# Four layers on eight cores: one change of many parts to a kernel with a written order

## Chip, cores and metric

The kernel runs on all 8 cores of one Trainium2 chip. Each core computes by itself: nothing is exchanged between them. The time is device microseconds of the slowest core. Two timed runs of the kernel before took 307.66 and 308.67 us (median 308.16); the profiled execution took 301.27 us.

## The reference

The input is x, 4 batches of 1024 tokens of width 128. Four layers follow, each as `x = x + layernorm(layer(layernorm(x)))`, where layernorm takes off the mean and divides by the deviation.

```python
# 1 attention without softmax, 16 heads of width 8, a running sum over tokens
q = elu(x Wq + bq) + 1;  k = elu(x Wk + bk) + 1;  v = x Wv + bv
o = q . cumsum(k (x) v);  y = o Wo + bo
# 2 experts: 16 of width 64, the 2 best by softmax score, and one shared
h = u * silu(g);  y = sum_e weight_e * (h_e W2_e) + shared
# 3 state model: 256 channels, 16 states each
x = silu(conv4(rmsnorm(x) in_w));  delta = softplus(x Wd1 Wd2 + b)
h = exp(delta A) h + delta x B;  y = (sum_n C_n h_n + D x) * silu(skip)
# 4 experts: 8 of width 341, the 2 best, weights by softmax of the two
```

## The kernel before, in words

A core takes half a batch as its own 512 tokens and the half before it (zeros for the first half), 1024 tokens in 8 tiles of 128, in two groups of four. Layers 1 and 2 are computed for both groups; from layer 3 on only the second group's result is wanted, and the first one gives the state at its start. X stays in on-chip memory throughout, with the tokens on the partitions.

Nothing is scheduled by a compiler. `ORDER` (lines 94 to 239) is a list for each engine, written out by hand or by a planner, of steps such as `('kv', 3)`; every engine works its own list through from top to bottom, and a step begins with waits on semaphores. A step that waits holds everything behind it on its engine. The DMAs are all issued by SP, in the order of lines 483 to 509.

Layer 1, tile by tile: VectorE's statistics (line 957) and POOL's deviation and shift (lines 523 to 572), ScalarE normalises (683), TensorE transposes, ScalarE copies (690), TensorE projects to q, k and v in PSUM bank 1 (1389), ScalarE makes the negative part, the values and the exponential (711 to 721), VectorE the features (1028). POOL multiplies k and v out to 1024 columns (`kv`, 585), TensorE sums them over the tokens with a triangle of ones into banks 3 and 4 (`sums`, 1342), VectorE multiplies by q (`query`, 1035) and adds up each group of eight (1048). What the tiles before contribute comes from a masked state (1043) times q (1372), in bank 6; VectorE adds both parts (line 1057), TensorE transposes the sum (1363), ScalarE copies it (702) and TensorE projects it to bank 7 (1398).

The end of a layer (`end`, lines 964 to 995) works on `ys`, which ScalarE has copied from PSUM (725, 781): statistics of it, POOL's reciprocal deviation `rsy` (527), VectorE's subtraction of the mean (980), `X = ys * rsy + X` (986), then the statistics of the new X. VectorE normalises X for the expert layers (1142).

Layers 2 and 4: `block` is six products for the gate and the up part of 128 hidden columns (1407, 1408, 1411), ScalarE's `silu` (767), VectorE's product (1161) and weighing by the routing row (1170), and `down` (1484). The weights are split in two parts by ScalarE and POOL (737, 648).

Layer 3: for the first group a gather of the entry state. For each of 16 states, ScalarE makes a power of the decay (882), POOL weighs it with the input (617) and VectorE multiplies by row B from PSUM and sums (1256). For the four states in `SUMMED` the power goes to PSUM, and VectorE weighs the row itself (1267), without POOL. Beside it the second group is prepared: four tap products (1552), silu, `dbc` (1559), softplus (836 to 854, 1208 to 1227). Then 16 scans of two halves (1282), each with a decay of ScalarE and an input of POOL (629), outputs (1291 or POOL's 640), and their sum on TensorE (1589).

## Time and profile before

| | us |
|---|---|
| median of two runs | 308.16 |
| profiled execution | 301.27 |
| its span on the slowest core (5) | 299.2 |
| spans of the other cores | 291.8 to 297.7 |
| TensorE busy | 244.1 (82%) |
| VectorE busy | 221.2 (74%) |
| ScalarE busy | 148.0 (49%) |
| POOL busy | 144.3 (48%) |

The busy shares are means over parts with different limits. The profile times one execution on the slowest core; a row names the engine, the line of the kernel and the operation, and the idle time before it with the instruction whose end released it. PE is TensorE, PEld its weight load, DVE VectorE, ACT ScalarE, SPq the queue of SP.

### The profile page before, as it was taken

The numbers are of one execution on the slowest core, as the hardware profiler recorded it, in microseconds if no ns is written. First come the engines' busy times: TensorE is split into PE (matmuls) and PEld (weight loads), VectorE is DVE, ScalarE is ACT, GpSimd is POOL, SyncE is SP. The second block draws the span as 40 slices with busy tenths as digits, with TensorE's granted clock in tenths as the row PEclk, the third lists the DMA queues.
The fourth block names the chain that finished last, engine by engine and source line by source line (L and its number), as shares of the span: only waits on it lengthen the run. The fifth ranks groups of instructions, "written<-read, shape, count | busy, mean of one in ns | idle before, by whom it ended". The sixth has DMA issues, their size and how long they took to land.

```text
span 299.2 us, 3166 instructions; the slowest of 8 cores (291.8 to 299.2 us)
## 1 busy us (share of the span) xinstructions
PE 244.1 (82%) x813; PEld 131.5 (44%) x813; DVE 221.2 (74%) x499; ACT 148.0 (49%) x299; POOL 144.3 (48%) x130
## 2 busy tenths in 40 slices
PE   3779986989999999698653459698779899999990
PEld 1335544565756534243211224344235575676640
DVE  4318998798878877936979898999957576536544
ACT  1445632446535574299796667656510362443310
POOL 2186966021203001678866798988971520522202
PEclk9979997799999999979655558979999999999997
DMA  4950000000000006000000000000000002222101
GB/s 114 244 170 0 4 0 1 0 0 3 0 0 2 0 1 216 22 2 0 0 0 0 1 0 1 0 0 0 0 0 2 1 0 81 80 79 79 28 0 35
DMA packets 6455, 8.73 MB, mean 29 GB/s; under 512 B 2147, under 2 KB 5027, under 8 KB 6438
## 3 DMA queue, kind: packets, MB, share of 16 engines
q1 hardware_dynamic: 6438, 8.53, 9.9%
q8 instruction: 7, 0.11, 0.2%
q14 instruction: 10, 0.08, 0.1%
HBM read 8.27 MB, written 0.26 MB: 29 GB/s over the span
## 4 chain that ended last, share of the span: by engine, by line
PE 55%; DVE 22%; issue 7%; ACT 6%; POOL 5%; DMA 3%; SPq 1%; POOLq 0%; DVEq 0%; ACTq 0%
PE PS L1484 12%; DVE mh L1282 7%; PE PS L1407 6%; PE PS L1411 5%; PE PS L1408 5%; PE PS L1589 5%; PE PS L1342 5%; PE PS L1552 3%; DMA X<-in_x 3%; PE PS L1468 2%; DVE mdB L1256 2%; ACT mpow L882 2%; DVE X L986 1%; PE PS L1579 1%; DVE bny L971 1%
## 5 line engine op out<-in xcount | busy, mean ns | idle before, releaser
L1579 PE MATMUL PS<-mparts,pickr 128*128 128x512 f32 x48 | 26.2, 622 | 22.9 <-DVE mdB L1256 14.2
L767 ACT ACTIVATE silu<-PS 128x512 f32<-128x512 f32 x40 | 23.5, 596 | 38.4 <-PE PS L1411 37.4
L629 POOL TENSOR_TENSOR mdB<-mdx,ys 128x1024 f32<-128x1024 f32 x16 | 37.5, 2355 | 5.2 <-DVE mdx L1235 2.1
L1282 DVE TENSOR_TENSOR_SCAN mh<-PS,entry,mdB 128x512 f32<-128x512 f32 x32 | 38.5, 1264 | 1.3 <-POOL mdB L629 1.3
L1484 PE MATMUL PS<-hidden,raw 128*128 128x512 f32 x80 | 38.5, 595 | 0.0
L1407 PE MATMUL PS<-z,wsplit 128*128 128x512 f32 x80 | 38.4, 480 | 0.0
L648 POOL TENSOR_TENSOR wsplit<-raw,wsplit 128x256 fp32r<-128x256 f32 x31 | 22.1, 732 | 32.9 <-ACT wsplit L737 32.9
L1161 DVE TENSOR_TENSOR hidden<-PS,silu 128x512 f32<-128x512 f32 x40 | 27.0, 684 | 11.7 <-PE PS L1411 4.9
L1589 PE MATMUL PS<-mP,ident 128*128 128x512 f32 x64 | 32.3, 639 | 3.6 <-DVE mP L1291 3.5
L1170 DVE TENSOR_TENSOR hidden<-PS,hidden 128x512 f32<-128x512 f32 x38 | 25.4, 686 | 11.9 <-PE PS L1468 11.8
L525 POOL TENSOR_TENSOR vx<-mvy,eps 128x4 f32<-128x4 f32 (+1 forms) x8 | 1.6, 197 | 66.7 <-DVE mvy L975 66.7
L617 POOL TENSOR_TENSOR mdB<-mpow,mdx 128x1024 f32<-128x1024 f32 x12 | 28.1, 2357 | 9.2 <-ACT mpow L882 9.1
L1411 PE MATMUL PS<-z,wsplit 128*128 128x512 f32 x80 | 31.6, 395 | 0.0
L1408 PE MATMUL PS<-z,wsplit 128*128 128x512 f32 x80 | 31.6, 395 | 0.0
L894 ACT ACTIVATE PS<-mdl,aneg 128x512 f32<-128x512 f32 x32 | 21.8, 690 | 13.8 <-DVE mh L1282 13.7
L1256 DVE SCALAR_TENSOR_TENSOR mdB<-PS,mdB 128x512 f32<-128x512 f32 x32 | 20.5, 687 | 9.6 <-POOL mdB L617 6.0
L1579 PEld LDWEIGHTS PS<-mparts,pickr 128*128 128x128 f32 x48 | 10.8, 234 | 37.6 <-DVE mdB L1256 19.3
L1331 PE MATMUL PS<-onesb 128*128 128x512 bf16 x93 | 22.6, 398 | 5.4 <-DMA carry<-in_carry 5.2
L1589 PEld LDWEIGHTS PS<-mP,ident 128*128 128x128 f32 x64 | 12.6, 203 | 19.1 <-issue 11.6
L1342 PE MATMUL PS<-akv,tri 128*128 128x512 f32 x32 | 19.0, 723 | 1.6 <-POOL akv L585 1.6
L1484 PEld LDWEIGHTS PS<-hidden,raw 128*128 128x128 f32 x80 | 14.9, 191 | 10.5 <-issue 7.7
L1407 PEld LDWEIGHTS PS<-z,wsplit 128*128 128x128 f32 x80 | 15.3, 191 | 7.4 <-issue 3.7
(185 smaller groups left out, 451.1 us busy)
## 6 DMA issues: line engine op xcount, KB each, us to landing
raw<-in_wm SPq DMA_DIRECT2D x10, 576.0 KB, 4.8
X<-in_x SPq DMA_DIRECT2D x2, 256.0 KB, 5.7
wtaps<-in_taps_wide SPq DMA_DIRECT2D x1, 512.0 KB, 4.1
out_x<-X SPq DMA_DIRECT2D x2, 128.0 KB, 1.9
wqkv<-in_wqkv SPq DMA_DIRECT2D x1, 192.0 KB, 4.4
raw<-in_wm SPq DMA_DIRECT2D x1, 192.0 KB, 2.4
wskip<-in_wskip SPq DMA_DIRECT2D x1, 128.0 KB, 3.9
win<-in_win SPq DMA_DIRECT2D x1, 128.0 KB, 3.8
```

The lines of the kernel that those rows point to most:

```text
L617: pool.tensor_tensor(mdB[:, n % 3], mpow[:, j % DECAYS], mdx[:, 0], ALU.mult)\
L629: pool.tensor_tensor(mdB[:, kk % 3], mdx[:, 1], mBs[n % 2].rearrange("p (o t) -> p o t", o=1).to_broadcast([P, 2, GW]), ALU.mult).then_inc ...
L1161: dve.tensor_tensor(buf["hidden"][:, kk % HIDDEN, :], bank(M_UP[kk % 2]), buf["silu"][:, kk % 2, :], ALU.mult)\
L1256: dve.scalar_tensor_tensor(mdB[:, n % 3, h, :], bank(S_POWER[h] if n in SUMMED else S_B[n % 2]), 1.0, mdB[:, n % 3, h, :], ALU.mult, ALU.m ...
L1282: dve.tensor_tensor_scan(mh[:, n % 3, h, :], bank(S_DEC[h]), mdB[:, kk % 3, h, :], entry[:, h, n:n + 1], ALU.mult, ALU.add).then_inc(MAM[" ...
L1342: r = mm(bank(3 + c), tri[:, :], akv[:, i % 2, 512 * c:512 * c + 512], start=True, stop=True)
L1407: mm(dst, w[0], x[:, 0], start=start, stop=False)
L1408: mm(dst, w[1], x[:, 0], start=False, stop=False)
L1411: return mm(dst, w[0], x[:, 1], start=False, stop=stop)
L1484: mm(bank(M_SUM), raw[:, s, b, 2, :], buf["hidden"][:, kk % HIDDEN, :], start=(k == 0), stop=(k == B - 1))\
L1579: return mm(bank(k), pickr[:, j:j + 1].to_broadcast([P, P]), mparts[:, g, :], start=True, stop=True)
L1589: r = mm(bank(S_SUM[h]), ident[:, :], mP[:, weighed_slot(n), h, :], start=False, stop=(n == ADDED[-1]))
```

## The change

Eleven things are done; the order of all four engines is written anew with them.

```diff
# 1 first tile of X alone; order of the first DMAs
+        LOADS = (range(0, 1), range(1, GT), range(GT, TILES))
             tokens(0)
-            consts(0)
-            consts(1)
             sp.wait_ge(dve_const, 1)
             for row in BIAS_ROWS:
                 ...
+            consts(0)
+            tokens(1)
+            consts(1)
             consts(2)
-            tokens(1)
+            tokens(2)
# 2 second bank for the projection
+        def qkv_bank(i):
+            return 2 if i in (1, 3, 5) else 1
-                if due(i):
-                    pe.wait_ge(ATT["qT_copied"], i)
+                if due(i - 1):
+                    pe.wait_ge(ATT["qT_copied"], max(j for j in range(i) if qkv_bank(j) == qkv_bank(i)) + 1)
# 3 attention output summed (and transposed) in PSUM
             def transpose_output(i):
-                pe.wait_ge(ATT["o_ready"], i + 1)
-                ...
-                pe.transpose(bank(0, P), ao[:, i % 2, :], ident[:, :])
+                q, o = i % 2, bank(6, P)
                 if due(i):
                     pe.wait_ge(ATT["oT_copied"], i)
+                    pe.wait_ge(ATT["qT_copied"], i + 1)
+                    pe.wait_ge(ATT["state_masked"], i)
+                    mm(o, asm[:, q, :], aqT[:, q, :], start=True, stop=False)
+                pe.wait_ge(ATT["o_ready"], i + 1)
+                mm(o, ao[:, q, :], ident[:, :], start=(i == 0), stop=True).then_inc(ATT["o_transposed"], 1)
             def output(i):
-                    dve.tensor_tensor(ao[:, q, :], bank(6, P), ared[:, :], ALU.add).then_inc(ATT["o_ready"], 1)
+                dve.tensor_reduce(ao[:, q, :], aprod[:, :].rearrange("p (c d) -> p c d", d=HD), AX_X, ALU.add)
# 4 centring on ScalarE, statistics from PSUM
             def attention_result(g):
                 act.wait_ge(ATT["y_ready"], GT * (g + 1))
-                act.activation(ys(ATTN, g), bank_tiles(7), ACT.Copy)
+                act.wait_ge(ep[ATTN], EP * g + 3)
+                for t in range(GT):
+                    r = act.activation(ys(ATTN, g)[:, t, :], bank_tiles(7)[:, t, :], ACT.Identity,
+                                       bias=mvn[:, ATTN, GT * g + t:GT * g + t + 1])
             def end(st, u, part):
-                    dve.wait_ge(ys_ok[st], u + 1)
+                    if st == ATTN:
+                        dve.wait_ge(ATT["y_ready"], GT * (u + 1))
+                        y = bank_tiles(7)
...
-                    for t in n:
-                        r = dve.tensor_scalar(y[:, t % GT, :], y[:, t % GT, :], mvy[:, t % GT, 0:1], None, ALU.subtract)
+                    dve.tensor_scalar(mvn[:, st, n.start:n.stop], mvy[:, a:a + len(n), 0], -1.0, None, ALU.mult)
# moe_result does the same; the state model's result is centred in place by
# center_scan on ScalarE (two tiles a unit)
# 5 normalising on ScalarE
+            def moe_normalize(m, u):
+                act.wait_ge(f["ln_shift"], u + 1)
+                act.wait_ge(x_ready[st], u + 1)
+                for t in tiles(st, u):
+                    r = act.activation(zm[:, t % GT, :], X[:, t, :], ACT.Identity, bias=mln[:, m, t:t + 1],
+                                       scale=RS[st][:, t:t + 1])
             def moe_prep(m, g, part):   # VectorE
-                    for t in tiles(st, u):
-                        r = dve.tensor_scalar(zm[:, t % GT, :], X[:, t, :], MV[st][:, t, 0:1], ...)
+                    dve.scalar_tensor_tensor(mln[:, m, n], MV[st][:, n, 0], -1.0, RS[st][:, n], ALU.mult, ALU.mult)
# 6 softplus by halves, on ScalarE (parts 8, 9) and VectorE (parts 9 to 11)
-                    act.wait_ge(MAM["abs_ready"], 2 * g + 2)
-                    act.activation(mab[:, :, :], mab[:, :, :], ACT.Exp, scale=-1.0)
+                        act.wait_ge(MAM["abs_ready"], 2 * g + h + 1)
+                        act.activation(mab[:, h, :], mab[:, h, :], ACT.Exp, scale=-1.0)
# 7 states summed from PSUM
-SUMMED = (4, 7, 10, 13)
+SUMMED = (0, 3, 6, 9)
# 8 the taps of the second group in two steps
-        ... ('sprep', 1, 1), ('B', 0, 0), ('B', 0, 1), ('sprep', 1, 3), ('B', 0, 2), ('skip',),
+        ... ('sprep', 1, 1), ('sprep', 1, 3), ('B', 0, 2), ('sprep', 1, 4), ('B', 0, 3), ('skip',),
# 9 on POOL: kv 0 before the last shift; the carry product early; 'taps' later
-        ('shift', 1), ('kv', 0), ('kv', 1), ...
+        ('kv', 0), ('shift', 2), ('kv', 1), ...
-        ('scales', 0), ('sprep', 0, 1), ('deviation', 1, 1, 0), ('scales', 1), ('residual',), ('sprep', 1, 1),
+        ('scales', 0), ('sprep', 0, 1), ('sprep', 1, 1), ('deviation', 1, 1, 0), ('scales', 1), ('residual',),
# 10 on ScalarE and VectorE, in the attention and before the gather
-        act: ('normalize', 7), ('oT', 3), ('qT', 5), ('result', 0), ('features', 6), ('qT', 6), ('zT', 7),
+        act: ('qT', 4), ('result', 0), ('normalize', 7), ('zT', 7), ('features', 6), ('split', 0, 8),
-        dve: ('query', 4), ('mask', 4), ('end', 0, 0, 0), ('feature', 6), ('output_row', 4), ('query', 5),
+        dve: ('query', 4), ('end', 0, 0, 0), ('mask', 3), ('output_row', 4), ('end', 0, 0, 1), ('feature', 6),
-        dve: ('suffix',), ('gather', 0), ('gather', 1), ('gather', 2), ('weigh_row', 4), ('gather', 3),
+        dve: ('suffix',), ('weigh_row', 0), ('gather', 0), ('gather', 1), ('gather', 2), ('weigh_row', 3),
# 11 on TensorE before the running sums of tile 5
-        pe: ('state', 4), ('qkv', 6), ('zT', 7), ('sums', 5)
+        pe: ('qkv', 6), ('oT', 4), ('zT', 7), ('state', 4), ('sums', 5)
```

The mask is kept in two buffers, state and output part of the attention are separate steps on TensorE, and a constant power is computed once on POOL at the start. The transposed output leaves bank 0 for bank 6.

## Rows read from the trace of the kernel before

**Rows 1.** Spans of the cores: us from first to last instruction, granted clock.

```profile
core 5: 299.2 us, clock 0.902
...
core 7: 291.8 us, clock 0.927
```

**Rows 2.** Busy time by stretch: length, busy us per engine (instructions), clock, DMA, GB/s.

```profile
24.00:38.00 14.00, 14.00 (x65) 8.43 (x64) 12.36 (x19) 9.33 (x33) 12.06 (x9) 1.00 0.01 2
38.00:55.30 17.30, 13.29 (x47) 7.60 (x46) 15.04 (x49) 6.06 (x18) 9.03 (x9) 0.82 0.00 0
60.00:115.00 55.00, 52.80 (x200) 30.86 (x200) 45.72 (x131) 29.39 (x57) 7.90 (x15) 1.00 0.01 2
126.70:167.30 40.60, 25.21 (x43) 9.74 (x43) 30.16 (x74) 34.91 (x55) 29.27 (x14) 0.68 0.00 0
168.60:221.20 52.60, 40.36 (x91) 18.22 (x89) 50.86 (x43) 32.40 (x56) 47.33 (x23) 0.84 0.00 0
```

**Rows 3.** Chain of waits, 0 to 66 us: start, duration, what.

```profile
1.76 0.42 SPq L472
...
5.23 7.98 DMA X<-in_x
...
16.39 1.91 POOL akv L585
...
23.61 1.83 PE PS L1342 x4
...
25.76 0.25 PE PS L1372 x2
```

**Rows 4.** Timeline, 40 to 56 us: start, duration, instruction, [idle before <- releaser].

```profile
42.41 0.46 PE L1372 MATMUL PS<-asm,aqT 128*128 128x128 f32 x2 [1.21 <-DVE ao L1057]
...
47.24 0.33 PE L1363 MATMUL PS<-ident,ao 128*128 128x128 f32 x1 [1.52 <-DVE ao L1057]
...
52.59 3.64 PE L1342 MATMUL PS<-akv,tri 128*128 128x512 f32 x4
...
55.37 1.10 PE L1407 MATMUL PS<-z,wsplit 128*128 128x512 f32 x1
```

**Rows 5.** Groups of VectorE, 16 to 60 us: busy, mean ns, idle before.

```profile
L1057 DVE TENSOR_TENSOR ao<-PS,ared 128x128 f32<-128x128 f32 x7 | 2.0, 291 | 0.5 <-DVE ared L1048 0.3
...
L1142 DVE TENSOR_SCALAR zm<-X,MV,RS 128x128 f32<-128x128 f32 x4 | 1.1, 342 | 0.0
```

**Rows 6.** Timeline, 115 to 128 us.

```profile
115.30 0.60 ACT L781 ACTIVATE ys<-PS 128x512 f32<-128x512 f32 x1 [0.75 <-PE PS L1402]
...
117.57 1.06 POOL L527 TENSOR_TENSOR rsy<-vx,mhalf 128x4 f32<-128x4 f32 x1
...
119.21 1.13 DVE L986 SCALAR_TENSOR_TENSOR X<-ys,rsy,X 128x128 f32<-128x128 f32 x4
...
126.89 0.69 ACT L800 ACTIVATE mxn<-PS,nw 128x512 f32<-128x512 f32 x1 [1.41 <-POOL mxn L607]
```

**Rows 7.** Timeline, 128 to 137 us.

```profile
131.32 0.69 DVE L1256 SCALAR_TENSOR_TENSOR mdB<-PS,mdB 128x512 f32<-128x512 f32 x1 [4.67 <-POOL mdB L617]
...
136.80 0.69 DVE L1256 SCALAR_TENSOR_TENSOR mdB<-PS,mdB 128x512 f32<-128x512 f32 x1 [1.85 <-PE PS L1579]
```

**Rows 8.** Groups, 123 to 168 us: busy, mean ns, idle before.

```profile
L882 ACT ACTIVATE mpow<-mlate,aneg 128x512 f32<-128x512 f32 x24 | 15.6, 708 | 0.0
...
L1267 DVE TENSOR_TENSOR mdB<-PS,mdx 128x1024 f32<-128x1024 f32 x4 | 4.9, 1221 | 0.9 <-issue 0.9
```

**Rows 9.** ScalarE's lines 785 and 716: ns least/median/most, first and last start.

```profile
L785 ACT ACTIVATE zs<-X,mr x8: 477/480/496, 95.8 to 125.0; 128x128 f32<-128x128 f32 x8
...
L716 ACT ACTIVATE av<-PS,carry x4: 361/361/361, 11.1 to 27.4; 128x128 f32<-128x128 f32 x4
```

**Rows 10.** Timeline, 234 to 293 us.

```profile
234.99 0.60 DVE L1142 TENSOR_SCALAR zm<-X,MV,RS 128x128 f32<-128x128 f32 x2 [0.40 <-POOL RS L527]
...
291.59 0.66 ACT L781 ACTIVATE ys<-PS 128x256 f32<-128x256 f32 x2 [0.25 <-PE PS L1402]
```

More of the change, by code:

```diff
@@ new lines @@
+        ('silu', 1, 1, 12), ('split', 1, 15), ('split', 1, 16), ('silu', 1, 1, 13), ('silu', 1, 1, 14),
+        ('silu', 1, 1, 15), ('silu', 1, 1, 16), ('split', 1, 17), ('split', 1, 18), ('split', 1, 19),
+        ('silu', 1, 1, 17), ('silu', 1, 1, 18), ('split', 1, 20), ('split', 1, 21), ('silu', 1, 1, 19),
+        ('silu', 1, 1, 20), ('silu', 1, 1, 21), ('sum', 1, 0), ('sum', 1, 1), ('moe_result', 1, 0),
+        ('moe_result', 1, 1)],
+    'dve': [
+        ('shift', 2), ('feature', 0), ('mask', 0), ('feature', 1), ('query', 0), ('output_row', 0), ('feature', 2),
+        ('query', 1), ('output_row', 1), ('feature', 3), ('mask', 1), ('query', 2), ('mask', 2), ('feature', 4),
+        ('output_row', 2), ('query', 3), ('output_row', 3), ('feature', 5), ('query', 4), ('end', 0, 0, 0),
+        ('mask', 3), ('output_row', 4), ('end', 0, 0, 1), ('feature', 6), ('mask', 4), ('query', 5), ('feature', 7),
+        ('prep', 0, 0, 0), ('mask', 5), ('output_row', 5), ('query', 6), ('output_row', 6), ('prep', 0, 0, 1),
+        ('mask', 6), ('route', 0, 0, 'total'), ('route', 0, 0, 'inverse'), ('route', 0, 0, 'score'),
+        ('route', 0, 0, 'largest 0'), ('route', 0, 0, 'equal 0'), ('route', 0, 0, 'ranked 0'),
+        ('route', 0, 0, 'highest 0'), ('query', 7), ('route', 0, 0, 'first 0'), ('route', 0, 0, 'others'),
+        ('output_row', 7), ('route', 0, 0, 'largest 1'), ('route', 0, 0, 'equal 1'), ('route', 0, 0, 'ranked 1'),
+        ('product', 0, 0, 0), ('route', 0, 0, 'highest 1'), ('product', 0, 0, 1), ('route', 0, 0, 'first 1'),
+        ('route', 0, 0, 'both'), ('route', 0, 0, 'weight'), ('route', 0, 0, 'part 0'), ('route', 0, 0, 'rest 0'),
@@ L148 @@
+        ('route', 0, 1, 'highest 1'), ('route', 0, 1, 'first 1'), ('route', 0, 1, 'both'), ('route', 0, 1, 'weight'),
         ('route', 0, 1, 'part 0'), ('route', 0, 1, 'rest 0'), ('route', 0, 1, 'part 1'), ('route', 0, 1, 'rest 1'),
[L149 to L151 removed]
+        ('route', 0, 1, 'part 2'), ('end', 1, 0, 0), ('product', 0, 1, 0), ('weigh', 0, 1, 0), ('product', 0, 1, 1),
@@ L161 @@
-        ('scan', 13), ('output', 13), ('scan', 14), ('scan', 15), ('output', 15), ('gate', 0), ('gate', 1), ('out', 0),
-        ('end', 2, 0, 0), ('out', 1), ('end', 2, 0, 1), ('end', 2, 1, 0), ('end', 2, 1, 1), ('prep', 1, 0, 0),
-        ('prep', 1, 1, 0), ('prep', 1, 1, 1), ('route', 1, 1, 'equal, ranked'), ('route', 1, 1, 'highest 0'),
-        ('route', 1, 1, 'first 0'), ('route', 1, 1, 'others'), ('route', 1, 1, 'largest 1'),
-        ('route', 1, 1, 'equal 1'), ('route', 1, 1, 'ranked 1'), ('route', 1, 1, 'highest 1'),
@@ new lines @@
+        ('output', 3), ('output', 4), ('scan', 5), ('scan', 6), ('scan', 7), ('output', 6), ('output', 7), ('scan', 8),
+        ('scan', 9), ('scan', 10), ('output', 9), ('output', 10), ('scan', 11), ('scan', 12), ('scan', 13),
+        ('output', 12), ('output', 13), ('scan', 14), ('scan', 15), ('output', 15), ('gate', 0), ('gate', 1),
+        ('out', 0), ('end', 2, 0, 0), ('out', 1), ('end', 2, 0, 1), ('end', 2, 1, 0), ('end', 2, 1, 1),
+        ('prep', 1, 0, 0), ('prep', 1, 1, 0), ('prep', 1, 1, 1), ('route', 1, 1, 'equal, ranked'),
@@ new lines @@
+        ('route', 1, 1, 'highest 0'), ('route', 1, 1, 'first 0'), ('route', 1, 1, 'others'),
+        ('route', 1, 1, 'largest 1'), ('route', 1, 1, 'equal 1'), ('route', 1, 1, 'ranked 1'),
+        ('route', 1, 1, 'highest 1'), ('route', 1, 1, 'first 1'), ('route', 1, 1, 'both'), ('route', 1, 1, 'chosen'),
+        ('product', 1, 1, 0), ('route', 1, 1, 'total'), ('route', 1, 1, 'inverse'), ('route', 1, 1, 'weight'),
+        ('product', 1, 1, 1), ('route', 1, 1, 'part 0'), ('route', 1, 1, 'rest 0'), ('route', 1, 1, 'part 1'),
```

452 lines of the change are left out of this document (232 added, 220 removed), and 18 rows, old and new, of the table ORDER.

## The prediction

> **What bounds it now.** I read the spans of the cores first. Core 5 is the slowest, 299.2 us, core 7 the fastest, 291.8 [rows 1]; the time of the kernel is the slowest core's. The profiled execution took 301.27 us, 2.1 over its span, and the median of the other two runs is 308.16, that is 6.9 above it. I make the sum against the profiled execution and take the same difference from the median.
>
> Then busy time by stretch [rows 2], which cuts the kernel into parts with different limits. In the middle of the attention (24 to 38 us) TensorE is busy all 14.0 us. From 38 to 55.3 it is not (13.3 of 17.3), its clock is 0.82, and VectorE is busy 15.0. In the first expert layer TensorE has 52.8 of 55.0 us. In the gather of the state model (126.7 to 167.3) no engine is full, but ScalarE has 34.9, VectorE 30.2 and POOL 29.3 of 40.6 us. In the scan VectorE has 50.9 of 52.6. What an edit is worth depends on which stretch it stands in.
>
> **Part by part, start.** The first row of the chain that matters is the load of the second half of X: issued at 5.23, landed 7.98 later; `kv` 0 on POOL began at 16.39 because the shift of that half stood ahead of it [rows 3]. The change puts `kv` 0 ahead of the last shift on POOL, but VectorE still does the statistics of that half before feature 0, and the load is issued one DMA (0.47 us) and one wait later. On core 5 there are 3.2 us from the landing (13.21) to `kv` 0; statistics and feature alone need about 1.8 of them, so 1.4 are won on POOL and 0.9 lost in the queue, +0.5. On a core whose half landed early the carry and the identity, on which TensorE's first wait stands, are issued behind a wait and three bias rows instead of ahead of them, at 0.42 us an issue [rows 3] up to 1.6 us later: -1.6. I take 0; the ends are +0.5 and -1.6.
>
> **Attention.** Between 24 and 38 us nothing can be won: TensorE is full, and the second projection bank lets `qkv` start earlier on an engine that has no room. The output sum costs there instead: the transposition of `ao`, one pass, becomes a product of two, and two passes took 0.25 us [rows 3], so 8 x 0.12 = 1.0 us more. The gain is behind 38 us. TensorE idled 17.3 - 13.3 = 4.0 us [rows 2], of which 1.21 and 1.52 waited directly for the add of line 1057 [rows 4], and that add is gone (0.29 us each [rows 5]). The four normalisings of line 1142 (4 x 0.34 [rows 5]) and the first four subtractions of line 980 also leave VectorE here. After the idle gap the clock was low, and four passes of `tri` took 3.64 us [rows 4] where they take 1.83 at full clock [rows 3]: 1.8 more. The ceiling is therefore 4.0 + 1.8 + 0.5 - 1.0 = +5.3. The normalising comes back on the path of the first expert transposition as four ACTIVATEs of 0.48 [rows 9], 1.9 for 1.4: -0.5. The floor is -1.6 - 1.0 - 0.5 = -3.1, nothing recovered. I take +3.2: all of the idle time that names line 1057 (2.7), the clock (1.8), less 1.0 and 0.5, and with 0.2 for the bank where ScalarE's copy of the query was late. It is nearer the ceiling because two of the waits name an instruction that disappears. What is late next is VectorE: the product and its reduction still alternate with the running sums through banks 3 and 4.
>
> **First expert layer.** TensorE's idle time is 2.2 us [rows 2]. VectorE gives away another four normalisings (1.4 us) and the subtractions of line 980; ScalarE gets them, and four centrings in place of each copy, ahead of a `silu` for which TensorE waits in the end. Ceiling +2.2; floor -1.7 (a copy of 0.60 [rows 6] becomes 1.44 in front of a `silu`, twice). VectorE is the fuller of the two (45.7 us against 29.4), so I take half of the ceiling, +1.1.
>
> **Its end.** The copy to `ys` (0.60) no longer stands before the statistics, which read PSUM: +0.6. The update of X began at 119.21, though `rsy` was done at 118.63 [rows 6], so VectorE's own queue held it 0.6 longer. Now ScalarE's four centrings gate it. The nearest row reads PSUM with a pointer scale, 0.361 each [rows 9]: 4 x 0.36 = 1.44, beside 1.3 of POOL. Of the 1.2 I keep 1.0. Further on ScalarE's `mxn` waited 1.41 us, the last of it for POOL's carry product (line 607), which stood behind the residual's scale [rows 6]; that step moves ahead on POOL, and of the 1.41 some 0.66 are the transpositions: +0.7. By the Trainium skill's page "ScalarE: Activation LUTs", section "Rules for kernel authors", an ACTIVATE with a pointer bias has about 0.3 us fixed and 0.83 ns per element; that would be 0.41 for each centring, an estimate, 1.64 for four, and the update of X 0.2 us later at each such place. The row has 0.36 and decides.
>
> **Gather.** VectorE waited 4.67 us before its first gather, for POOL's first product, and 1.85 us before its third for a row broadcast that TensorE had queued behind eight tap products [rows 7]. With states 0, 3, 6, 9 as the ones summed from PSUM, the weighing of row 0 (1.22 [rows 8]) and gather 0 (two halves of 0.69 that overlap a little, 1.3) stand in the first wait, 2.5 together; POOL's first product in turn waits for a second power, two halves of 0.71 [rows 8] that overlap a little, 1.3 us later. The taps in two steps win 1.0 of the 1.85. Softplus by halves lets VectorE begin half an exponential earlier, but VectorE has gathers to do meanwhile, so I count nothing; if those run out it is worth some 0.6. Sum for end and gather: 1.0 + 0.7 + 2.5 - 1.3 + 1.0 = +3.9. The ceiling is ScalarE's load: 40.6 - 34.9 = 5.7 [rows 2], and 1.7 before it, +7.4. The floor is 0.
>
> **Scan.** VectorE has 1.7 us of room in 52.6 [rows 2]; 0, with +-1. One split moves between POOL's inputs there and hides behind VectorE.
>
> **Second expert layer.** At its entry each unit's normalising (0.60 for two on VectorE [rows 10]) becomes a small product and two ACTIVATEs of 0.48: -0.5 for the last unit, and -0.1 for the centring of the state model's result: -0.6 (ends -1.1 and 0). TensorE is full afterwards, 0 with +-1. At the end the first of the two copies at 291.59, 0.66 for both [rows 10], no longer stands before the statistics: +0.4 with its handover.
>
> **Sum.** 0 + 3.2 + 1.1 + 3.9 + 0 - 0.6 + 0.4 = 8.0. That gives 293.3 for an execution like the profiled one and 300.2 against the median.
>
> **Rivals.**
> First, the gather gives nothing back. ScalarE, VectorE and POOL are within 6 us of each other there, and a step taken off one waits for the next. For it: 34.9 of 40.6. Then 8.0 - 3.2 = 4.8, 303.4 us. Chance 0.18.
> Second, the attention gives nothing back, because VectorE (15.0 of 17.3) keeps the order and the start is later on most cores. Then 8.0 - 4.2 = 3.8, 304.4. The second bank then does nothing at all. Chance 0.13.
> Third, both reach their ceilings: 5.3 + 1.1 + 7.4 - 0.6 + 0.4 = 13.6, 294.6. Chance 0.13. For it speaks core 7, which kept its clock and ended 7.4 us before core 5 [rows 1].
> Fourth, slower. Place: TensorE before `sums` 5. In the new order it must transpose tile 7 first; ScalarE normalises tile 7 only after `result` 0, and that now waits for VectorE's end step behind query 4. From the end of query 4: 1.3 of statistics, 1.44 of centrings, 0.49, and a transposition, 3.4 us, of which TensorE can fill about 1.3. If that idle 2.1 drops the clock as the gap at 47.24 did, some 10 us of work up to the first block runs at 1.2 GHz, 8 us more after what was idle anyway, and the attention's 3.2 is lost: 308.16 - 4.8 + 8 = 311.4. It decides from the point at which the clock between sums 5 and the first block stays under 0.7. Against it: before, a similar gap cost only until the next sums were done. Chance 0.08.
>
> **Numbers.** The forecast has 0.48, with a range of its own from 296.5 to 304. About 2% (6.2 us) is what a measurement of this kernel tells from no change, so faster means below 302.0. Of the forecast's 0.48 I put 0.33 below that, of the third all 0.13, of the first 0.05, of the second 0.02: 0.53. Slower than 314.3 needs the fourth and bad luck besides, or something I don't see: 0.07. Within 2%: 0.40. The range goes from 293 (most of the third) to 306.5 (the upper ends of the first two) and leaves out the fourth.
>
> **What would show it.** Right: `kv` 0 starts right after feature 0; the first 1407 product at about 51 instead of 55.37 [rows 4], with the low clock before it gone; the update of X at the layer's end 1 us after the transpositions less than before; the first gather without a wait of 4.7 us; the first scan some 8 us earlier than 168.6. Wrong: idle time of TensorE with ScalarE's line 683 or the new centring named before sums 5; the gather still over 39 us long; `silu` waiting behind centrings; a carry that lands after 6 us.

## The result, and the profile after

The changed kernel took 298.62 us, median of 11 executions (289.82 to 301.21), the kernel before beside it 308.27 (302.44 to 309.54, 10 executions). The ratio of the executions that were compared is 0.9433, 95% interval 0.935 to 0.9517: faster, by 5.7%. I had forecast 300.2 against 308.16, 2.6%.

In most executions of the kernel before some pairs of cores have a lower TensorE clock and a span some 11 us longer, and the 0.9433 sets these against executions of the changed kernel that have none; with no such core on either side it is 299.1 us (median of 16 executions, 297.6 to 303.3) against 290.7 (7 executions, 289.8 to 293.6), 8.4 us or 2.8%, and the totals and stages below are read so.

Spans by core of the changed kernel's profiled execution, us and granted clock; cores 2 and 3 are such a pair, 0, 1, 6 and 7 are not:

```profile
core 0: 285.4 us, clock 0.926
core 1: 284.5 us, clock 0.930
core 2: 296.2 us, clock 0.855
core 3: 297.1 us, clock 0.860
...
core 7: 284.5 us, clock 0.925
```

Against [rows 1] the quickest core went from 291.8 to 284.5. Now busy time by stretch on core 7 of the changed kernel, in the columns of [rows 2] (length, busy time of TensorE, its weight loads, VectorE, ScalarE, POOL, clock, DMA, GB/s):

```profile
24.00:38.00 14.00, 12.48 (x60) 7.76 (x58) 12.11 (x33) 8.55 (x31) 10.36 (x10) 1.00 0.01 2
38.00:50.30 12.30, 10.47 (x51) 6.73 (x50) 9.46 (x23) 7.28 (x28) 7.72 (x7) 1.00 0.00 1
60.00:100.00 40.00, 39.92 (x150) 24.02 (x150) 31.76 (x90) 21.44 (x40) 7.74 (x13) 1.00 0.00 1
117.60:156.70 39.10, 25.33 (x47) 11.15 (x46) 30.36 (x77) 34.75 (x58) 30.99 (x14) 0.69 0.00 1
156.70:211.80 55.10, 42.86 (x104) 19.72 (x104) 50.72 (x45) 32.19 (x56) 51.47 (x28) 0.88 0.00 0
```

To be seen: behind 38 us the clock is 1.00 where [rows 2] has 0.82; in the first expert layer TensorE has 39.92 of 40 us; in the gather the busy times are those of [rows 2] (ScalarE 34.75, VectorE 30.36) but for 1.7 us more on POOL, and the stretch is shorter by idle time.

The timeline of TensorE in the attention, same core:

```profile
38.44 0.33 PE L1409 MATMUL PS<-ident,aphi 128*128 128x128 f32 x1 [0.25 <-DVE aphi L1086]
41.39 1.98 PE L1397 MATMUL PS<-akv,tri 128*128 128x512 f32 x4 [0.97 <-POOL akv L601]
45.28 1.04 PE L1488 MATMUL PS<-wg,zf 128*128 128x16 f32 x8 [0.49 <-ACT z L769]
46.17 1.96 PE L1397 MATMUL PS<-akv,tri 128*128 128x512 f32 x4
48.66 0.47 PE L1458 MATMUL PS<-z,wsplit 128*128 128x512 f32 x1
```

The longest gap is 0.97 us and names POOL's key-value product; the two gaps of [rows 4] that named the add are gone, the last sums took 1.96 us and not 3.64, and the first expert block starts at 48.66 (55.37 in [rows 4]; the kernel before has 49.2 to 55.3 over its eight cores).

The end of the first expert layer and the head of the gather, same core:

```profile
105.94 0.88 DVE L1024 BATCH_NORM_STATS2 bny<-PS 128x6 f32<-128x128 f32 x4
...
107.54 1.14 ACT L815 ACTIVATE ys<-PS,mvn 128x128 f32<-128x128 f32 x4 [1.41 <-DVE mvn L1033]
107.59 1.33 POOL L537 TENSOR_TENSOR rsy<-vx,mhalf 128x4 f32<-128x4 f32 x1
...
108.96 1.14 DVE L1042 SCALAR_TENSOR_TENSOR X<-ys,rsy,X 128x128 f32<-128x128 f32 x4 [0.30 <-POOL rsy L537]
...
115.99 0.69 ACT L844 ACTIVATE mxn<-PS,nw 128x512 f32<-128x512 f32 x1 [0.75 <-PE PS L1453]
116.33 1.19 DVE L1322 TENSOR_TENSOR mdB<-PS,mdx 128x1024 f32<-128x1024 f32 x1
...
117.56 0.69 DVE L1311 SCALAR_TENSOR_TENSOR mdB<-PS,mdB 128x512 f32<-128x512 f32 x1
...
121.66 0.69 DVE L1311 SCALAR_TENSOR_TENSOR mdB<-PS,mdB 128x512 f32<-128x512 f32 x1 [2.78 <-POOL mdB L633]
```

From the end of the transpositions to the update of X it is 3.0 us (105.94 to 108.96), 3.9 before (115.30 to 119.21 [rows 6]). `mxn` waits 0.75 us for a transposition, not 1.41 for POOL. The weighing of row 0 (116.33) and gather 0 (117.56) stand where VectorE waited 4.67 us [rows 7]; 2.78 of waiting is left.

**By stage.** Each number is a median over cores, us, between the same instructions in both kernels: the mean start of the first running sums; from there to the first expert block; to the first tap product; to the first scan; to the state model's output product; to the last down product. The first two lines are two executions of the kernel before, the next two are of the changed one; the others are the experiments.

```
                start  attention  layer 1  gather  scan  layer 2
before           16.2    35.3      72.3     40.9   56.6   64.0
before_again     15.9    35.2      72.6     40.9   56.2   64.0
after            15.8    33.1      68.2     39.0   55.4   64.6
after_again      16.1    33.2      68.1     39.0   55.6   64.7
no_attn          16.1    35.6      75.4     38.9   55.2   64.6
no_ssm           16.6    33.2      71.2     41.1   56.2   65.4
on_vector        16.6    42.1      74.8     39.4   55.8   64.1
late_sum         15.7    33.2      68.1     45.8   56.4   65.6
late_carry       16.6    33.2      68.8     39.0   55.8   64.7
one_bank         16.7    39.4      68.1     39.0   55.3   64.7
moved_only       16.0    33.8      68.1     39.0   56.7   64.7
extra_step       15.8    34.6      68.5     39.0   55.6   64.4
norm_vec         16.3    37.8      69.1     39.0   55.6   64.0
center_vec       16.0    34.6      72.2     39.0   58.8   65.8
end_order        15.9    33.1      70.5     39.0   55.5   64.6
soft_whole       16.4    33.2      68.6     39.4   55.7   64.4
second_back      15.8    33.2      68.1     39.0   55.4   64.0
two_loads        15.1    33.5      68.2     39.0   56.3   64.8
carry_first      15.2    33.2      68.1     39.0   55.4   64.7
both             14.8    33.5      68.2     38.9   55.2   64.2
```

Within the changed kernel attention, first layer and gather repeat to 0.1 us or so over nearly all cores and both executions; that is what makes single edits readable here. In other kernels the attention does not repeat so well: one execution of the kernel before has 32.6 to 36.9 over its cores, norm_vec 35.1 to 40.5, and the granted clock goes with it (below). The scan's column scatters by 0.5, and in some cores by 3 us (its end meets a low clock or not), so I read nothing under 1 us from it. From before to after: 0, 2.1, 4.3, 1.9, 0.9, -0.6, and 0.5 behind the last down product: 9.1 us.

### The profile page after: what moved, and what is told of

Same layout as the page of the kernel before. It is cut to its first block, busy times and chain, and to the rows that moved or that the text cites. A ratio compares the mean times of both kernels' runs of the same rounds, so it can differ in the third digit from the quotient of the medians.

```text
span 297.4 us, 3223 instructions; the slowest of 8 cores (284.5 to 297.4 us)
## 1 busy us (share of the span) xinstructions
PE 253.6 (85%) x821; PEld 139.7 (47%) x821; DVE 213.3 (72%) x472; ACT 155.9 (52%) x332; POOL 145.5 (49%) x135
## 4 chain that ended last, share of the span: by engine, by line
PE 64%; DVE 11%; ACT 9%; POOL 6%; issue 5%; DMA 2%; SPq 1%; POOLq 0%; DVEq 0%; ACTq 0%
PE PS L1536 11%; PE PS L1646 11%; PE PS L1458 6%; PE PS L1459 6%; PE PS L1462 6%; PE PS L1397 4%; PE PS L1386 3%; ACT mpow L927 3%; PE PS L1636 3%; PE PS L1520 2%; DMA X<-in_x 2%; POOL mdB L633 2%; DVE mh L1337 2%; DVE X L1042 1%; PE PS L1453 1%
## 5 line engine op out<-in xcount | busy, mean ns | idle before, releaser
L1636 PE MATMUL PS<-mparts,pickr 128*128 128x512 f32 x48 | 29.0, 681 | 21.2 <-DVE mdB L1311 13.9
L1536 PE MATMUL PS<-hidden,raw 128*128 128x512 f32 x80 | 41.5, 642 | 0.0
L1458 PE MATMUL PS<-z,wsplit 128*128 128x512 f32 x80 | 39.2, 489 | 0.0
L1214 DVE TENSOR_TENSOR hidden<-PS,silu 128x512 f32<-128x512 f32 x40 | 27.1, 685 | 16.7 <-PE PS L1462 10.6
L1646 PE MATMUL PS<-mP,ident 128*128 128x512 f32 x64 | 37.6, 734 | 1.3 <-DVE mP L1346 1.1
L1459 PE MATMUL PS<-z,wsplit 128*128 128x512 f32 x80 | 33.3, 416 | 0.0
L1462 PE MATMUL PS<-z,wsplit 128*128 128x512 f32 x80 | 33.3, 416 | 0.0
L939 ACT ACTIVATE PS<-mdl,aneg 128x512 f32<-128x512 f32 x32 | 21.8, 690 | 16.7 <-DVE mh L1337 16.6
L1636 PEld LDWEIGHTS PS<-mparts,pickr 128*128 128x128 f32 x48 | 11.6, 249 | 38.6 <-DVE mdB L1311 17.9
L1386 PE MATMUL PS<-onesb 128*128 128x512 bf16 x93 | 24.4, 423 | 5.2 <-DMA carry<-in_carry 5.2
L1646 PEld LDWEIGHTS PS<-mP,ident 128*128 128x128 f32 x64 | 14.7, 233 | 18.8 <-issue 14.4
L1536 PEld LDWEIGHTS PS<-hidden,raw 128*128 128x128 f32 x80 | 16.1, 205 | 13.5 <-issue 9.0
L1458 PEld LDWEIGHTS PS<-z,wsplit 128*128 128x128 f32 x80 | 16.5, 206 | 7.4 <-issue 4.1
L601 POOL TENSOR_TENSOR akv<-aphi,av 128x1024 f32<-128x1024 f32 x8 | 15.6, 1949 | 7.8 <-DVE aphi L1086 7.8
```

The lines of the kernel that those rows point to most:

```text
L1214: dve.tensor_tensor(buf["hidden"][:, kk % HIDDEN, :], bank(M_UP[kk % 2]), buf["silu"][:, kk % 2, :], ALU.mult)\
L1386: mm(bank(k), onesb[:, :], onesb[:, :].rearrange("p (o t) -> p o t", o=1).to_broadcast([P, 4, P]), start=True, stop=True)
L1458: mm(dst, w[0], x[:, 0], start=start, stop=False)
L1459: mm(dst, w[1], x[:, 0], start=False, stop=False)
L1462: return mm(dst, w[0], x[:, 1], start=False, stop=stop)
L1536: mm(bank(M_SUM), raw[:, s, b, 2, :], buf["hidden"][:, kk % HIDDEN, :], start=(k == 0), stop=(k == B - 1))\
```

## The experiments

**Both kernels again.** No edit.

> The kernel before, unchanged, to learn how its executions stand to its profiled one. Theory A: the profiled execution (301.27 us, all cores at a granted clock of 0.90 to 0.93) is what this kernel takes when all cores keep that clock, and the 308 of most others holds pairs of cores at about 0.855 whose spans are some 7 to 10 us longer than those of the rest; then executions with all cores at 0.89 or more end at 300 to 303. Theory B: 308 is what it takes with all cores at 0.89 or more, and the profiled execution was a lucky one; then there are executions of 306 to 309 with every core at 0.89 or more.

> The changed kernel, unchanged, beside the kernel before. Theory A: with all cores at 0.91 or more it ends at 289.8 to 293.6, which is 8 to 12 us under the kernel before in the same condition (ratio 0.960 to 0.975), and the rest of the 0.943 is a comparison of unlike executions. Theory B: the ratio is 0.943 in like condition too, 17 us.

Measured: the kernel before 300.84 us in the one of six executions whose cores all have a clock of 0.89 or more (spans 290.3 to 298.7); the other five 307.9 to 309.0, each with one to three pairs of cores at 0.83 to 0.85 and spans of 305 to 307. The changed kernel 290.15, 290.48 and 293.12 in the like condition. In a later study, on another chip, all eleven executions of the kernel before have no such core, and take 297.6 to 301.1. Theory A, but for its lower bound of 300. Where the time of such a core lies, by the busy time by stretch of two cores of one execution of the kernel before, core 0 and core 3:

```profile
60.00:115.00 55.00, 52.77 (x195) 29.54 (x195) 44.38 (x127) 28.95 (x55) 9.15 (x17) 1.00 0.08 28
222.80:240.00 17.20, 17.20 (x78) 11.14 (x79) 11.53 (x50) 4.13 (x9) 5.06 (x10) 0.81 0.01 1
240.00:260.00 20.00, 20.00 (x68) 13.25 (x67) 10.85 (x22) 7.15 (x17) 4.63 (x7) 0.81 0.21 60
260.00:280.00 20.00, 20.00 (x63) 12.80 (x63) 9.60 (x16) 6.90 (x16) 5.85 (x9) 0.81 0.19 59
```

```profile
240.00:260.00 20.00, 20.00 (x72) 12.42 (x72) 11.99 (x19) 6.75 (x15) 5.97 (x9) 1.00 0.24 67
```

TensorE is full in both; core 0 has 0.81 of the clock through the whole second expert layer (72.6 us, core 3 63.9), and had 1.00 in the first. It is at 0.81 already in the gather (0.99 from 128 to 132 us, 0.81 from 132 to 138). No edit of either kernel bears on it.

**The gather.** The state model's part undone as a whole, then one edit of it at a time.

```
-SUMMED = (0, 3, 6, 9)
+SUMMED = (4, 7, 10, 13)
```

> The changed kernel with the state model's part undone: states 4, 7, 10, 13 summed from PSUM instead of 0, 3, 6, 9, softplus over both halves at once, the taps in one step, the carry product of POOL behind the residual's scale, and the order of all engines from the end of the first expert layer to the last scans as in the kernel before. The centring and normalising on ScalarE stays. Theory A (the 2.0 us between taps and first scan and the 0.9 in the scan are these edits): 3 to 4.5 us slower than the changed kernel, with the first gather waiting some 4 us again. Theory B (the gather is bound by the load of ScalarE, and its length is shorter only because it starts in another relation to the engines' queues): under 1 us slower.

> The changed kernel with states 4, 7, 10, 13 summed from PSUM instead of 0, 3, 6, 9 (POOL weighs powers 0, 3, 6, 9, VectorE rows 4, 7, 10, 13, at the places of the kernel before); nothing else. Theory A (the two steps now at the head of VectorE's queue fill a wait for POOL): from taps to first scan 1.2 to 2.5 us longer (39.0 us in the changed kernel, 41.0 before), the first gather 3 us later and waiting for POOL. Theory B (ScalarE's load sets the length of the gather): under 0.5 us.

no_ssm: 297.6 us (4 executions, 297.07 to 297.85), 6.9 more than the changed kernel: 3.1 in the first layer's end, 2.1 in the gather, 0.6 in the scan, 0.8 in the second layer's entry. late_sum: 299.6, 8.9 more, 6.8 of them in the gather, nothing before it. So to put back this one choice, with the steps of VectorE and POOL that belong to it, costs more than to put back the whole part; the rest of the order is made for it. (A few of POOL's weight splits and two steps of VectorE moved too, all behind the gather.) The timeline of VectorE in late_sum's gather, core 3:

```profile
120.48 0.69 DVE L1319 SCALAR_TENSOR_TENSOR mdB<-PS,mdB 128x512 f32<-128x512 f32 x1 [4.01 <-POOL mdB L641]
...
122.80 0.69 DVE L1319 SCALAR_TENSOR_TENSOR mdB<-PS,mdB 128x512 f32<-128x512 f32 x1 [1.01 <-POOL mdB L641]
...
143.15 1.23 DVE L1330 TENSOR_TENSOR mdB<-PS,mdx 128x1024 f32<-128x1024 f32 x1 [2.08 <-issue]
...
150.30 1.30 DVE L1270 SCALAR_TENSOR_TENSOR mw<-PS,mab 128x512 f32<-128x512 f32 x2 [3.36 <-ACT PS L896]
```

and the waits from 110 to 160 us on the same core (time in total, how often, longest):

```profile
POOL mdB L641 <- DVE mdB L1319: 9.5, 2, 8.1
DVE mdB L1319 <- POOL mdB L641: 7.1, 4, 4.0
ACT PS L935 <- DVE mdB L1319: 5.8, 3, 4.2
```

The gap at the head is back (4.01). But most of the loss is further on: the late sums hold ScalarE (it writes powers into PSUM and waits 4.2 us for a gather to free the bank), ScalarE's softplus is late for that, VectorE waits 3.36 for it, and POOL 8.1 for VectorE. A loop of three engines, each of which has room.

The carry product:

```
 pool: ('sprep', 0, 1), -('sprep', 1, 1), ..., ('residual',), +('sprep', 1, 1)
```

> The changed kernel with POOL's carry product of the second group back behind the residual's scale, as in the kernel before; nothing else. Theory A (ScalarE's mxn waits for it at the end of the first expert layer): 0.7 us later there and at the first scan. Theory B (what ScalarE waits for there is the transposition): 0 to 0.2 us.

0.7 in the first layer's column, nothing else. Theory A, to the number.

```
-    for h in range(2):
-        act.activation(mab[:, h, :], mab[:, h, :], ACT.Exp, scale=-1.0)
+    act.activation(mab[:, :, :], mab[:, :, :], ACT.Exp, scale=-1.0)
```

> The changed kernel with softplus over both halves at once on ScalarE and VectorE. Theory A (VectorE has gathers to do meanwhile, the prediction's 0): 0 to 0.3 us from taps to first scan (39.0). Theory B (the plus of line 888, on which VectorE still waits, comes a half later): 0.6 to 1.5 us longer.

0.4 in the gather on the median, 38.7 to 40.0 over the cores, and 292.2 us in two executions. Closer to theory A. Another 0.5 stands before the taps (68.6 for 68.1), where neither theory looked; the halves are worth some 0.9 in all.

**The first expert layer.** TensorE's and ScalarE's steps in its second half as before:

```
-pe: ..., ('sprep', 0, 5), ..., ('block', 0, 1, 7), ('block', 0, 1, 8), ...
+pe: ..., ('block', 0, 1, 7), ('block', 0, 1, 8), ..., ('sprep', 0, 5), ...
```

> The changed kernel, whose instructions are all kept, with the steps of TensorE and ScalarE in the second half of the first expert layer in the order of the kernel before (TensorE from the second spread row of the second unit, ScalarE from its silu 5, both to the first powers). Theory A (of the 3.1 us that the run no_ssm lost between first block and taps, 0.7 was the carry product and the rest this order): 1.5 to 2.5 us longer than 68.1 there. Theory B (the rest came from the taps in one step and whole softplus): under 0.4 us.

2.4 us: theory A. With the carry product's 0.7 that is the 3.1 of no_ssm. Busy time by stretch of end_order's core 0, and of core 5 of after_again:

```profile
48.60:105.00 56.40, 53.70 (x208) 32.44 (x208) 44.40 (x127) 30.91 (x61) 9.65 (x16) 1.00 0.00 1
```

```profile
48.90:105.00 56.10, 55.32 (x214) 33.58 (x213) 45.63 (x130) 32.24 (x63) 9.64 (x16) 1.00 0.00 1
```

TensorE has 2.7 us of idle time in the one and 0.8 in the other: the new order closes gaps in an engine that looked full at 52.8 of 55 [rows 2].

**Centring and normalising.** Both back on VectorE; then each alone.

```
-    act.activation(ys[:, t], PS[:, t], ACT.Identity, bias=mvn[:, st, t:t + 1])
+    act.activation(ys, PS, ACT.Copy);  dve.tensor_scalar(y[:, t], y[:, t], mvy[:, t, 0:1], None, ALU.subtract)
-    act.activation(zm[:, t], X[:, t], ACT.Identity, bias=mln[:, m, t:t + 1], scale=RS)
+    dve.tensor_scalar(zm[:, t], X[:, t], MV, RS, ALU.subtract, ALU.mult)
```

> The changed kernel with centring and normalising back on VectorE: the statistics read the copy, VectorE subtracts the mean, ScalarE only copies (one instruction for four tiles), VectorE writes zm; the step that ends the first four tiles' statistics in the first expert layer stands behind two products again, as in the kernel before. All the rest stays. Theory A (VectorE's relief made the first expert layer shorter, 73.1 us from the first block to the taps before, 68.1 now): 2 to 4 us slower, most of it in that stretch. Theory B (TensorE is full there; the new order of its queue gave the gain): that stretch is under 1 us longer, and the entry of the second expert layer is 0.5 us shorter.

> The changed kernel with the normalising for both expert layers (zm) back on VectorE, one instruction for each tile, and the centring left on ScalarE. Theory A (each engine's load): attention 0.5 us shorter, since the path to the first transposition loses a small product and two slower instructions, the first expert layer up to 1 us longer, the entry of the second (64.6 us from the state model's output to the last down product) 0.5 us shorter. Theory B (the normalising is what relieved VectorE in attention and first layer): 2 us or more longer up to the taps.

> The changed kernel with the centring alone back on VectorE: the statistics still read PSUM, ScalarE copies the four tiles in one instruction behind them, VectorE subtracts the mean; the normalising stays on ScalarE. VectorE's first end step of the first expert layer stands where the kernel before had it. Theory A (what cost the run on_vector 7.4 us in the attention is that VectorE waits for ScalarE's copy in the middle of its queue): the attention 2 to 5 us longer than 33.2, and the stretch to the taps 1 to 4 us longer than 68.1. Theory B (the cost was the normalising): both under 1 us longer.

on_vector: 307.5 us, 16.8 more than the changed kernel and 8 more than the kernel before: attention +8.9, first layer +6.7. Neither theory had that size. norm_vec: attention +2.0 on the best cores and +7.3 on the worst, first layer +1.0, entry of the second layer -0.6. center_vec: attention +1.1 to +2.4, first layer +4.1 (with the later end step on VectorE in it). The timeline of norm_vec, core 1, where TensorE transposes the normalised tiles:

```profile
44.13 0.65 PE L1451 MATMUL PS<-ident,zm 128*128 128x128 f32 x4 [1.74 <-DVE zm L1193]
```

and its busy time by stretch around that gap:

```profile
40.40:44.10 3.70, 1.98 (x4) 0.68 (x4) 3.70 (x6) 0.00 (x0) 3.34 (x3) 1.00 0.01 2
44.10:52.50 8.40, 8.26 (x31) 5.87 (x31) 6.82 (x15) 3.86 (x19) 1.27 (x1) 0.59 0.00 0
```

VectorE is full in the first stretch and TensorE has half of it; behind it core 1 had 0.59 of the clock and needed 8.4 us for what core 3 of the same run did in 5.5 at 1.00:

```profile
45.90:51.40 5.50, 5.28 (x30) 3.63 (x31) 5.03 (x11) 2.35 (x11) 1.27 (x1) 1.00 0.00 0
```

So the normalising in the attention's last stretch is worth 2.0 us by its own time, and 2.5 to 2.8 more on the cores (1 and 6) whose clock fell behind the gap and nowhere else. The worst cores (0, 4 and 7; 38.2 to 40.5) had a second stretch at half clock at 15 to 24 us, so their excess is not the gap's alone.

**The attention.** One projection bank, and the order it needs; then this order with both banks.

```
-            return 2 if i in (1, 3, 5) else 1
+            return 1
 pe: qkv 1, 4, 5 behind qT 0, 3, 4;  act: qT 0, 1, 3, 4, 5 ahead of the features behind them
```

> The changed kernel with one projection bank: qkv of each tile waits for the copy of the tile before's transposed query, and so qkv 1, 4 and 5 stand behind qT 0, 3 and 4 on TensorE, and ScalarE's copies qT 0, 1, 3, 4, 5 ahead of the features behind them. The output is still summed in PSUM. Theory A (the second bank does nothing, since TensorE is full from 24 to 38 us): from the first sums to the first expert block under 0.3 us longer (33.2 us in the changed kernel, 35.2 before). Theory B (the second bank is what the attention won by): 1.5 us or more longer.

> The changed kernel with both banks, but with TensorE's and ScalarE's steps in the order of the run one_bank. It tells the bank from the order: one_bank took 39.3 us from the first sums to the first expert block, the changed kernel 33.2. Theory A (the bank itself counts, the second qkv runs while the first one's copies go on): 33.2 to 35 us, so 4 to 6 of the 6.1 come from the bank. Theory B (the order counts, the bank nothing, as rival 2 of the prediction has it): 38.5 us or more.

6.2 us more with one bank and 0.6 with the order alone: 5.5 for the bank. Part of that is the clock: every core of one_bank has 3.4 us at half clock between 38 and 49 us, no core of moved_only has. The expectation of rival 2, that the bank does nothing, falls. The timeline of TensorE in one_bank, core 4:

```profile
26.75 0.32 PE L1384 MATMUL PS<-biasb,onesb 128*128 128x384 bf16 x1 [0.82 <-ACT aqT L721]
...
31.39 0.32 PE L1384 MATMUL PS<-biasb,onesb 128*128 128x384 bf16 x1 [0.52 <-ACT aqT L721]
...
39.09 0.46 PE L1384 MATMUL PS<-biasb,onesb 128*128 128x384 bf16 x1 [3.36 <-ACT aqT L721]
```

The projection waits for ScalarE's copy of the query, three times. But the kernel before had one bank too, with 35.2 us: it is this kernel's order that leans on the second.

```
-    dve.tensor_reduce(ao, aprod, ...)
+    dve.tensor_reduce(ared, aprod, ...);  dve.tensor_tensor(ao, ared, ared, ALU.max)
```

> The changed kernel with one more instruction of 128x128 on VectorE behind each of the eight reductions of the attention's output, which repeats the reduced value; the output goes on from its result. It puts the price of the add (line 1057 before, 0.29 us and its wait) back, and leaves the sum in PSUM. Theory A (VectorE's chain sets the pace behind 38 us and hardly before): 1.0 to 2.5 us longer from the first sums to the first expert block (33.2 us). Theory B (TensorE sets it, the add was hidden): under 0.4 us.

1.4 us more on five cores, 2.5 to 2.8 on the other three, two of which had 3.4 us at half clock behind 36 us and one at 16: theory A. Eight instructions of 0.29 are 2.3 us, so some 60% of it shows where the clock holds.

The attention undone as a whole:

> The changed kernel with the start and the attention undone: X in two loads, the output added on VectorE instead of in PSUM, one projection bank, and the order of all engines up to the first expert blocks as in the kernel before. Theory A (the attention's gain reaches the end in full): 2.8 us slower on a typical core and up to 5 where TensorE's clock falls behind the idle gap at 47 us; first expert block at 51 to 54 us instead of 48.8. Theory B (the order of the queues behind it takes most of it back): the first block is later by that much, but the first scan by under 1 us.

299.6 us in all. The attention is 2.4 us longer, as expected (34.5 to 38.2 over the cores, all with a stretch at half clock). But the first layer is 7.3 longer than in the changed kernel and 3 longer than in the kernel before, which neither theory had. Two orders, each tuned for its own neighbour, were joined at the first blocks, and that may be why; no run tests it. As a measure of what the attention's gain is worth at the end the run is of no use, and I don't take it as one.

**The start, and what can be had back.**

```
-        LOADS = (range(0, 1), range(1, GT), range(GT, TILES))
+        LOADS = (range(0, GT), range(GT, TILES))
-            tokens(0);                       wait; bias;  consts(0); tokens(1); consts(1)
+            tokens(0); consts(0); consts(1); wait; bias;  consts(2); tokens(1)
```

> The changed kernel with X in two loads, the carry and the identity loaded ahead of the bias rows, and one shift fewer on POOL; POOL's first key-value product stays ahead of the last shift. Theory A (what is won by the lone first tile is lost by the later carry): the first sums start at 14 to 18 us as in all runs, mean within 0.4 of 16.1. Theory B (the first tile alone gives time to start the projections early): mean 17 us or more.

> The changed kernel with its three loads of X, but the carry and the identity issued behind the first tile and ahead of the wait and the bias rows. Theory A (the late carry is what costs the start its gain): first sums at 15.1 or earlier on the mean of the cores. Theory B (the third load, or what VectorE and POOL do for it, costs it): 15.7 or later.

15.1 and 15.2 us; the runs with the late carry have 15.7 to 16.7 (13.8 to 19.0 over their cores). That is 0.1 beyond the bound of carry_first's theory A and far from B: the late carry costs some 0.9 us against the changed kernel's two executions (15.8 and 16.1), and the third load gives nothing (15.2 with it, 15.1 without). In no kernel is the start of one core worth a reading: only means over eight.

```
-    dve.scalar_tensor_tensor(mln[:, m, n], ...)          # and two ACTIVATEs
+    if m == 1: dve.tensor_scalar(zm[:, t], X[:, t], MV, RS, ALU.subtract, ALU.mult)
```

> The changed kernel with the normalising for the second expert layer alone back on VectorE; the first layer's stays on ScalarE. Theory A (at that entry VectorE has nothing else to do, so two quick instructions beat a small product and two slower ones; norm_vec had 64.0 us from the state model's output to the last down product, the changed kernel 64.6): 0.6 us shorter there, all else as in the changed kernel, so 0.6 us faster than it. Theory B (norm_vec's 0.6 came from something else that it moved): no difference.

> The changed kernel with the two edits that looked better the other way round: X in two loads with the carry and the identity ahead of the bias rows (two_loads: first sums at 15.1 us on the mean of the eight cores, 15.7 to 16.5 in the runs with three loads), and the second expert layer's normalising on VectorE (second_back: 64.0 us to the last down product, not 64.6). Theory A (both hold and add up): 1.2 to 1.6 us faster than the changed kernel on a typical core, first sums at 14.8 to 15.4 on the mean. Theory B (the start's difference was the scatter of the loads): first sums at 15.7 or later, 0.6 us in all.

second_back: 64.0 us in the second layer, 288.43 and 289.72. both: 288.1 on the median of five executions (286.89 to 289.62), 2.6 under the changed kernel's 290.7, though on another chip; its cores are at 284.6 on the mean, the changed kernel's at 286.2, 1.6 less, the upper end of theory A. Beside it no execution of the kernel before has a core at the lower clock, so its ratio is one of like with like: 0.9648, 95% interval 0.9599 to 0.9698. carry_first, which is the changed kernel but for one DMA's place, has 0.9718 (0.9652 to 0.9784), and that is the nearest to a clean ratio for the change itself.

## Why the prediction was right or wrong

**The step that failed is the base, the step from the profiled execution to the median.** I made the sum (8.0 us) against an execution of 301.27 and carried the 6.9 us to the median over as a constant, with a sentence and no look at what the 6.9 were. They are another clock in the second expert layer on pairs of cores: 72.6 us instead of 63.9. The changed kernel has it too, in 7 of its 11 executions, so the medians differ by 9.6 (308.27 to 298.62) and like with like by 8.4, but the compared ratio stands for 17 us. The sum itself, 8.0, is near the 8.4; part of that is luck, since its terms missed in both directions, as follows. The granted clock by stretch would have shown it only in an execution that has it; what stood in front of me was that the profiled execution is 6.9 us under the median and has 0.902 on its slowest core [rows 1], so that the 6.9 had to be something this trace did not hold. A rival "the base is another one" with its own price belonged there.

**Start, forecast 0, measured 0.** Two effects cancel, as forecast; the cost of the late carry is 0.9 of the 1.6 I allowed. That the gain is POOL's `kv` 0 ahead of the last shift is the reading of [rows 3], and no run takes it out alone. The lone first tile gives nothing.

**Attention, forecast +3.2, measured 2.1** (3.8 on the slowest core). The term of the clock, 1.8 us, is too small, and the rest of the terms, +1.4, is too large. In the two executions of the kernel before, 15 of 16 cores fall to half clock behind the gap, for 6.8 to 10.2 us. Core 7 of the profiled execution is the exception. It runs like core 3 up to and through the same gap, and then keeps its clock. Busy time from the end of that gap to the first expert block, and the instructions, core 3 and then core 7:

```profile
43.50:51.60 8.10, 6.85 (x25) 4.77 (x26) 6.05 (x18) 3.27 (x7) 3.85 (x3) 0.62 0.00 1
43.50 0.33 PE L1363 MATMUL PS<-ident,ao 128*128 128x128 f32 x1 [1.52 <-DVE ao L1057]
...
48.85 3.65 PE L1342 MATMUL PS<-akv,tri 128*128 128x512 f32 x4
51.62 1.10 PE L1407 MATMUL PS<-z,wsplit 128*128 128x512 f32 x1
```

```profile
43.70:49.20 5.50, 4.13 (x24) 3.00 (x25) 5.03 (x14) 1.92 (x6) 3.87 (x3) 1.00 0.01 1
43.70 0.33 PE L1363 MATMUL PS<-ident,ao 128*128 128x128 f32 x1 [1.52 <-DVE ao L1057]
...
47.83 1.96 PE L1342 MATMUL PS<-akv,tri 128*128 128x512 f32 x4
49.23 0.80 PE L1407 MATMUL PS<-z,wsplit 128*128 128x512 f32 x1
```

The one needs 8.1 us and the other 5.5; their whole stages are 35.3 and 32.6. So the clock was worth 2.7 us and not 1.8. The changed kernel keeps it on all 16 cores of its two executions, with 33.1 us, 0.5 more than core 7 had before. But the new order has one tile's output between the last running sums (46.17) and the first block (48.66), 2.49 us apart, where core 7 had 1.40; up to the start of the last sums it was 31.2 us on core 7 and is 30.7 now. At full clock the attention therefore gives some 0.6 us where I had 1.4, and the larger part of its gain is that the clock no longer falls. That is read from one core of one execution: no other core of the kernel before kept its clock. The slowest core's 3.8 has another 1.7, for a stretch at half clock from 18 to 22 us (0.72 from 16 to 22).

The add does stand on the path of the changed kernel (extra_step, 1.4 at full clock, of the 2.7 I took), and so does the normalising behind 38 us (norm_vec). Wrong: "0.2 for the bank". In the new order it is 5.5. The price of a bank can't be had from the old order, since an order is made for its banks.

**First expert layer, forecast +1.1, its end +1.7, measured 4.3 together.** The term that was mis-sized is the layer. Its end came as worked out: X 0.9 earlier (forecast 1.0), the carry product 0.7 (0.7). The layer gave about 2.7 instead of 1.1, and it is the order of the queues (end_order, 2.4), which I had not costed: I had read the diff's edits of instructions and not its moves here. My ceiling was 2.2, TensorE's idle time from 60 to 115 us [rows 2]; I took half. From the first block to 10.5 us before the taps TensorE idled 2.4 us before and 0.8 after, so 1.6 of the gain is idle time. The rest is work that stands elsewhere in the new order, that one tile's output among it, so the border between these two stages is not quite the same in both kernels. Together they were forecast at 6.0 and gave 6.4.

**Gather, forecast +2.2, measured 1.9.** Right in sum and in mechanism at its head (wait of 4.67 to 2.78 with 1.9 us of work in its place). Wrong in what hangs on it: alone, the choice of states is worth 6.8 us in this order, where I had 1.2. Rival 1, that steps taken off one engine would only wait for the next, fell: the stretch is 1.9 us shorter, with ScalarE and VectorE as busy as before. **Rival 2**, that the attention gives nothing back, fell by its number (2.1) and by its word on the bank; without the clock it would have been closer (0.6 up to the last sums).

**Scan 0, measured 0.9 with a scatter as large. Second layer -0.6, measured -0.6 to -0.7, and second_back shows it is the normalising. End +0.4, measured 0.5.**

**Centring.** The row's 0.361 us [rows 9] stands: 0.368 from PSUM.

```profile
L744 ACT ACTIVATE ys<-PS,mvn 128x128 f32<-128x128 f32 x8 | 2.3, 368 | 0.7 <-DVE mvn L1033 0.7
L785 ACT ACTIVATE zm<-X,mln,RS 128x128 f32<-128x128 f32 x4 | 1.6, 482 | 0.6 <-DVE mln L1196 0.6
```

The same function from SBUF with a pointer scale as well takes 0.482. By the Trainium skill's page "ScalarE: Activation LUTs", section "Rules for kernel authors", the estimate for a centring was 0.41; the trace has 0.368, below it.

**Rival 4** had its place wrong: before sums 5 TensorE idles 0.97 us and names POOL, and the clock stays at 1.00. Its mechanism, a gap of 1 to 2 us behind which some cores get half the clock for several us, is what norm_vec shows at 44.13 us, and what the kernel before shows on 15 of 16 cores. **Rival 3** (294.6) was too high a gain in both places.

Not settled: why the same gap drops the clock on one core and not on the next, and which pairs of cores have the low clock in an execution.

## What to carry to other kernels

Before a sum is set against a median, ask whether the profiled execution is of the median's kind; a gap of 2% between them is a term of its own. Where a diff moves steps as well as editing them, the moves want their own line in the sum: here the order was worth as much as any edit, a bank forecast at 0.2 us cost 5.5 when taken out and a choice of states forecast at 1.2 cost 6.8, and a part put back whole (no_ssm) can cost less than one of its lines. Read single edits at stage landmarks on every core: 0.6 us showed clearly there, in totals that scatter by 3. Read the granted clock of each core beside them: one core that kept it told more of the attention's gain than the edits did.

## What the runs showed of the hardware

In an execution on all eight cores TensorE can be held at 0.81 of its clock on pairs of cores (0 and 1, 2 and 3, 4 and 5, 6 and 7) from the gather on (in before_again from 130 to 132 us) and through the second expert layer, while other pairs of the same die have 1.00, and all had 1.00 in the first layer, where TensorE has 52.8 of 55 us. The Trainium skill's page "TensorE: Matmul & The Clock Gate", section "Seeing it yourself", names a current limit at 13/16, for a whole die; the level fits the rows, the pairs don't. An instruction of VectorE of 0.29 us behind a reduction cost 60% of itself. A gap of 1.74 us on TensorE (norm_vec) cost nothing more on core 3 and 2.9 us more on core 1, and the kernel before's gap of 1.52 us was followed by half clock on core 3 and not on core 7, a difference of 2.6 us.
